# The first norm of the last layer put on by ScalarE, two sums of that layer on GpSimd

**Profile.** How to read it: one execution, slowest core, us unless ns; L and a number is a source line. 1 busy time by engine, 2 the same in 40 slices (tenths; PEclk the granted TensorE clock), 3 DMA queues, 4 the chain that set the end, 5 groups by cost and what they waited for, 6 DMA issues and landing times. The chain is left out here.

```text
span 4719.7 us, 70430 instructions
## 1 busy us (share of the span) xinstructions
PE 4300.1 (91%) x26802; PEld 2715.9 (58%) x26802; DVE 2804.7 (59%) x5658; ACT 2467.2 (52%) x4857; POOL 1436.7 (30%) x1342
## 2 busy tenths in 40 slices
PE   5899999999999999999999999999999999989375
PEld 3565656565565656565565656565565656554264
DVE  5256476665657576665657576675657566646255
ACT  1346555554646555554656555454645555465264
POOL 2440324324141424223141423224141423210233
PEclk9899999999999999999999999999999999998798
DMA  3100000000000000000000000000000000000155
GB/s 134 58 9 1 2 8 5 8 5 8 6 8 2 4 8 5 8 6 8 6 8 2 4 8 6 8 6 8 5 8 2 4 8 4 1 4 2 45 195 181
DMA packets 53891, 95.54 MB, mean 20 GB/s; under 512 B 11410, under 2 KB 30642, under 8 KB 52274
## 3 DMA queue, kind: packets, MB, share of 16 engines
q1 hardware_dynamic: 38914, 57.29, 3.7%
q10 hardware_dynamic: 7024, 21.37, 1.2%
q0 software_dynamic: 7616, 12.37, 0.9%
HBM read 35.26 MB, written 31.62 MB: 14 GB/s over the span
## 5 line engine op out<-in xcount | busy, mean ns | idle before, releaser
L975 ACT ACTIVATE probs<-st 123x512 f32<-123x512 f32 (+2 forms) x2688 | 1505.6, 602 | 1108.0 <-PE st L714 659.7
L1240 DVE TENSOR_REDUCE mpart<-rg 128x1 f32<-128x400 f32 (+1 forms) x3072 | 1615.3, 569 | 403.7 <-PE rg L814 220.3
L563 POOL TENSOR_TENSOR prob_sum<-prob_sum,probs 123x1024 f32<-123x1024 f32 (+1 forms) x384 | 931.6, 2426 | 1062.9 <-ACT probs L975 1035.8
L814 PE MATMUL rg<-k,q 128*128 128x400 f32 (+1 forms) x2048 | 737.0, 405 | 102.8 <-POOL q L602 33.6
L814 PEld LDWEIGHTS rg<-k,q 128*128 128x128 f32 x2048 | 382.4, 191 | 378.3 <-DVE mpart L1240 125.1
L718 PE MATMUL st<-q,k 128*123 128x512 f32 (+1 forms) x1664 | 542.9, 407 | 1.4 <-ACT q L1055 1.1
L755 PE MATMUL av<-probs,v 123*9 123x256 f32 (+1 forms) x6656 | 515.9, 381 | 0.0
L750 PE MATMUL av<-probs,v 123*64 123x256 f32 (+1 forms) x3328 | 450.8, 392 | 0.0
L585 POOL TENSOR_TENSOR veps<-mv,eps 128x2 f32<-128x2 f32 x96 | 18.7, 195 | 1327.8 <-DVE mv L1159 1326.4
L709 PE MATMUL st<-q_hi,ctx_hi 128*123 128x512 f32 (+1 forms) x832 | 397.8, 478 | 18.5 <-ACT probs L975 11.7
L812 PE MATMUL rg<-ctx_hi,q_hi 128*128 128x400 f32 (+1 forms) x1024 | 395.5, 415 | 5.8 <-ACT v L1012 3.0
(11 more groups left out here) (277 smaller groups left out, 6340.0 us busy)
## 6 DMA issues: line engine op xcount, KB each, us to landing
w_now<-w SPq DMA_DIRECT2D x46, 512.0 KB, 3.8
sent_rows<-q ACTq DMA_DIRECT2D x10, 1664.0 KB, 23.6
scratch<-in_ctx SPq DMA_DIRECT2D x16, 799.5 KB
h_in<-sent_rows SPq DMA_DIRECT2D x23, 256.0 KB, 3.1
w_raw<-y_rows SPq DMA_DIRECT2D x16, 256.0 KB, 5.4
x_in<-in_x SPq DMA_DIRECT2D x16, 128.0 KB, 5.1
x_keep<-xr SPq DMA_DIRECT2D x16, 128.0 KB, 1.7
w_raw<-in_w ACTq DMA_DIRECT2D x4, 512.0 KB, 7.3
```

The source lines that it names most:

```text
L563: e.tensor_tensor(prob_sum[0:n, g, :], prob_sum[0:n, g, :], probs[0:n, s % 2, :], ALU.add).then_inc(sum_done, 1)
L814: mm(o, q1[:, g, h, qs], k1[:, g, cols], start=True, stop=True).then_inc(ring_ready, 1)
L975: e.activation(probs[0:n, s % 2, half * 512:(half + 1) * 512], st[0:n, k % 3, :], ACT.Exp, scale=SCALE0 if layer == "s0" else SCALE1).then ...
L1240: e.tensor_reduce(held[:, hq, part:part + 1], bank[:, 0:MXW[part]], AX.X, ALU.max).then_inc(ring_dve, 1)
```

**Old kernel.**

| | us |
|---|---|
| time, median of 3 runs (4722.52 to 4724.36) | 4724.13 |
| profiled execution, its own time | 4721.43 |
| span of that execution | 4719.7 |
| TensorE matmuls busy | 4300.1 (91%) |
| VectorE busy | 2804.7 (59%) |
| ScalarE busy | 2467.2 (52%) |
| GpSimd busy | 1436.7 (30%) |
| granted TensorE clock, mean | 0.976 |

**Task.**

```python
x = x + layer2_attention(...)            # item rows after the third part
x = layernorm(x)                         # hb: a plain norm ahead of the last layer
h = layernorm(x) * ln1_g + ln1_b         # the first norm of the last layer
q, k, v = h @ Wq + bq, h @ Wk + bk, h @ Wv + bv
x = x + causal_attention(q, k, v) @ Wp + bp
n = layernorm(x) * ln2_g + ln2_b
x = x + mixture_of_8_experts(n)          # top 2 of 8, gate on n
```

**Modification.** Ahead of the first norm's turn, VectorE now writes only the normalised rows. After the turn features lie on partitions, so ScalarE's copy out of PSUM applies gain and offset as a per-partition scale and bias, which setup turns into columns (`gains`). The sum with the projection's bias (`hbp`) and the final sum (`x4`) become pieces of GpSimd. The weights of `ln1c` and `lnCb` go down, so that the maxima are spread anew.

```diff
-WEIGHT = { ... "ln1c": 25, ... "lnCb": 30, ... }
+WEIGHT = { ... "ln1c": 8, ... "lnCb": 25, ... }
...
-    ev[7] += [("xnT3", last)]
+    ev[7] += [("xnT3", last), ("hbp", last)]
...
+    ev[37] += [("x4", last)]
...
 # GpSimd
+                elif kind == "hbp":
+                    e.wait_ge(xn1_ready, XN1_AT["xnT3", m])
+                    e.tensor_tensor(hb[:, :, :], hb[:, :, :], bp.unsqueeze(1).broadcast_to([128, QT, D]), ALU.add).then_inc(hb_ready, 1)
+                elif kind == "x4":
+                    e.wait_ge(stats_ready, NORM_AT["lnC", m])
+                    e.tensor_tensor(x_now, x_now, hb[:, :, :], ALU.add).then_inc(x4_ready, 1)
...
 # TensorE: setup, and waits of k3 and v3 for the turned rows
+            for k, row in enumerate((g1, b1)):
+                ins = e.transpose(av0[:, k * 128:(k + 1) * 128], row, ident[:, :])
+            ins.then_inc(setup_mm, 1)
...
 # ScalarE
-                    e.copy(to[:, :], o[:, 0:T]).then_inc(ring_act, 1)
+                    if kind == "xnT3":
+                        e.activation(to[:, :], o[:, 0:T], ACT.Identity, bias=gains[:, 1:2], scale=gains[:, 0:1]).then_inc(ring_act, 1)
+                    else:
+                        e.copy(to[:, :], o[:, 0:T]).then_inc(ring_act, 1)
...
 # VectorE
+            step(e.tensor_copy(gains[:, :], av0[:, 0:256].rearrange("p (k d) -> p k d", k=2)[:, :, 0]))
...
+            def last_norm(u, x, first):
...
+                scaled(xn1, x, 1, first).then_inc(xn1_ready, 1)
...
                 elif kind == "ln1b":
+                    if m > 0:
+                        e.wait_ge(x4_ready, m)
                     link(scaled(hb, x_now, 1, ("wo1", m)))
                     statistics(hb, 1)
                 elif kind == "ln1c":
-                    gained_norm(("xnT3", m), hb, ("ln1b", m), g1, b1)
+                    last_norm(("xnT3", m), hb, ("ln1b", m))
                 elif kind == "wo3":
-                    link(e.tensor_tensor(hb[:, :, :], hb[:, :, :], bp.unsqueeze(1).broadcast_to([128, QT, D]), ALU.add))
+                    e.wait_ge(hb_ready, m + 1)
                     residual(u, hb[:, :, :], hb[:, :, :])
...
                 elif kind == "lnCb":
                     gained_norm(("xnT4", m), hb, ("lnC", m), g2, b2)
-                    e.tensor_tensor(x_now, x_now, hb[:, :, :], ALU.add).then_inc(x4_ready, 1)
```

More of the change, by code:

```diff
@@ L68 @@
 WEIGHT = {"max0": 6, "max1": 6, "max3": 7, "k1": 7, "norm0": 41, "norm1": 5, "norm3": 5, "shift0": 12,
-          "wo0": 14, "wo0b": 8, "ffn": 14, "ffnb": 8, "lnX": 10, "lnXb": 8, "wo1": 14, "ln1b": 18, "ln1c": 25, "wo3": 5,
-          "lnC": 10, "lnCb": 30, "up": 7, "ctx": 6, "q0": 7, "router": 7, "choose": 25, "place": 20, "mask": 6,
+          "wo0": 14, "wo0b": 8, "ffn": 14, "ffnb": 8, "lnX": 10, "lnXb": 8, "wo1": 14, "ln1b": 18, "ln1c": 8, "wo3": 5,
+          "lnC": 10, "lnCb": 25, "up": 7, "ctx": 6, "q0": 7, "router": 7, "choose": 25, "place": 20, "mask": 6,
           "diag1": 13, "diag3": 13, "k3lo": 13, "v3": 7}
@@ L241 @@
 UP_AT = count(("up",))
+XBO_AT, HBP_AT, X4_AT, SENT_AT = count(("xbo",)), count(("hbp",)), count(("x4",)), count(("send",))
 AV1 = [u for u in PIECES if u[0] == "av1"]
@@ L256, in l0 @@
     return (m * G0 + g) * C + c
-NSETUP, S_LR, S_FC, S_PR, NPOOL = 62, 3, 50, 59, 26
+NSETUP, S_LR, S_FC, S_PR, NPOOL = 63, 3, 50, 59, 26
 UNITS = 2 * B * T // TT + E - 1
@@ L312, in build @@
         gate_b = rows[:, 7 * 128:7 * 128 + E]
+        gains = sb("gains", [128, 2])
         m_qk = sb("m_qk", [128, H0, 128])
@@ L431, in build @@
         x4_ready = sem("x4_ready")
+        hb_ready = sem("hb_ready")
         kept = sem("kept")
@@ L575, in piece @@
                 kind, m = u[0], u[1]
+                x_now = xr[:, m % 3, :, :]
                 if kind == "xbo":
@@ L599, in piece @@
                     e.wait_ge(rs_ready, max(NORM_AT[u], 1))
+                    e.wait_ge(xbo_ready, max(XBO_AT[u], 1))
+                    if HBP_AT[u]:
+                        e.wait_ge(hb_ready, HBP_AT[u])
+                    if X4_AT[u]:
+                        e.wait_ge(x4_ready, X4_AT[u])
+                    if SENT_AT[u]:
+                        e.wait_ge(to_ready, SENT_AT[u])
                     for i, j in enumerate(POOL_SLOTS):
@@ L902, in piece @@
                 elif kind == "k3":
+                    if u[2] == 0:
+                        e.wait_ge(ring_act, ACT_AT["xnT3", m])
                     two_heads(u, wk3, xnT_h, u[2])
                 elif kind == "v3":
+                    e.wait_ge(ring_act, ACT_AT["xnT3", m])
                     project(u, xnT_h, wv3)
@@ L1139, in _ @@
             e.wait_ge(setup_mm, 4)
+            step(e.tensor_copy(gains[:, :], av0[:, 0:256].rearrange("p (k d) -> p k d", k=2)[:, :, 0]))
+            e.wait_ge(setup_mm, 5)
             step(e.tensor_copy(wfc[:, :], av1[:, :]))
-            e.wait_ge(setup_mm, 5)
+            e.wait_ge(setup_mm, 6)
             step(e.tensor_copy(wpr[:, :, :].rearrange("p m d -> p (m d)"), st[:, 2, :]))
@@ L1178, in gained_norm @@
                     e.wait_ge(ring_ready, AT[XN1[n - 2]] + 1)
-                if u[0] == "xnT3" and u[1] > 0:
-                    e.wait_ge(sent, 128 * u[1])
                 link(scaled(xn1, x, 1, first))
@@ L1183, in gained_norm @@
                 e.tensor_tensor(xn1[:, :, :], xn1[:, :, :], offset.unsqueeze(1).broadcast_to([128, QT, D]), ALU.add).then_inc(xn1_ready, 1)
+            def last_norm(u, x, first):
+                n = XN1_AT[u]
+                if n > 1:
+                    e.wait_ge(ring_ready, AT[XN1[n - 2]] + 1)
+                if u[1] > 0:
+                    e.wait_ge(sent, 128 * u[1])
+                scaled(xn1, x, 1, first).then_inc(xn1_ready, 1)
             def negmax(layer, m, g):
@@ L1208, in piece @@
                 kind, m = u[0], u[1]
-                if kind in BY_ACT or kind in ("xbo", "gap", "av0", "av1"):
+                if kind in BY_ACT or kind in ("xbo", "gap", "av0", "av1", "hbp", "x4"):
                     return
```

**Effect.** Run time stayed within half a per cent, down by 0.33%.

The changed kernel took 4710.45 us in the median (8 runs, 4706.39 to 4716.37), the kernel before 4725.14 us (8 runs, 4722.52 to 4731.49). The ratio is 0.9967 with a 95% interval of 0.9958 to 0.9977: faster by 14.7 us. The profiled execution of the changed kernel took 4713.52 us, 3.1 us over its median; that of the kernel before took 4721.43 us, 3.7 us under its median, so the two profiles lie closer together than the medians.

A forecast was written before the change was run, and what follows sets the result against it. The prediction took the kernel to be bound by TensorE, 91% busy, so only its waits could be regained. It summed 14.5 + 1.3 - 1 to about 15 us saved, giving 4709 us, range 4696 to 4721 us.

The forecast's parts named there:

- TensorE's wait behind the bias pass is worth 14 to 16 us, and nearly all of it will go: Between projection and residual: TensorE idles 1.01 us behind VectorE's bias pass; over 16 items removal gives 14 to 16 us.
- The moved maxima can move small waits by some us either way: First half: lowered weights start score maxima a few places earlier, moving small waits some us either way; not summed.
- The norm passes are not what TensorE waits for in the steady stretch: First norm's gain and offset passes on VectorE, about 0.43 us each, do not hold up TensorE in the steady stretch.
- GpSimd has slack for two more sums, unless they lengthen TensorE's wait for the diagonal copies: GpSimd takes two sums of about 0.73 us per item in its slack; the diagonal-copy wait was 31.4 us before.
- the way to a slower kernel: Moved maxima and GpSimd's extra sums lengthen the diagonal-copy wait by 2 us an item, ending near 4741 us; slower: 0.07.
- The uncovered last item gains 1.3 us: After the last item, nothing hides the chain: first norm loses about 0.9 us, the projection's sum another 0.4 us.
- Setup loses 1 us: In setup, two added turns and a small copy cost an estimated 1 us.

**Why the prediction came out right, and where it was wrong.**

The forecast was 4709 us, made up of 14.5 us for the bias pass, 1.3 us for the uncovered last item, and 1 us lost in setup; measured were 4710.45 us, a ratio of 0.9967 (0.9958 to 0.9977). That the total came so near is in good part luck: none of the three terms was measured as forecast, and a part that the sum left out, the new spread of the score maxima, was needed for the gain.

The main cause of the measured gain is that the time per item, one of the 16 batch items, fell by 1.86 us where TensorE keeps its full clock (265.86 to 264.0 us): 1.27 us at the last projection's residual, where TensorE no longer waits for VectorE's bias pass, and 0.7 us in score tiles 5 to 11 of the first attention, mostly by the lower weights that spread the score maxima anew. About 0.8 us of that was taken back by TensorE's clock. Once per item TensorE sits idle for 2.2 us until GpSimd has written its diagonal blocks of the queries (the diagonal copies); behind that wait it was granted the lower clock, 1.2 in place of 2.4 GHz, in 10 of 14 items in place of 3, and each such item took about 1.5 us longer. With only the bias sum moved to GpSimd and the two weights lowered, without the new norm and the final sum, the ratio was 0.9977 (0.9968 to 0.9986); neither of the two alone moved the time (0.9995 and 0.9998, both intervals across 1).

- **TensorE's wait behind the bias pass is worth 14 to 16 us, and nearly all of it will go**: this is the step that failed. The wait did go, in every item, and its stretch even shrank by 1.27 us in place of 1.0. But with the bias sum moved alone the kernel took 4725.9 us against 4728.5: all 14 items then had the low clock behind the wait for GpSimd's diagonal copies, at about 1.5 us each, and the mean item stayed at 266.2 us. With that idle time filled by 11 matmuls whose results are overwritten, the same kernel took 4706.8 us against 4725.7, and no item had the low clock. A wait that is removed was taken as time that is gained; the clock stood between. The forecast size appears only in company: with the weights, the norm and the final sum changed and the bias sum left on VectorE the ratio was 0.9996, and with it moved too 0.9967, about 14 us.
- **The moved maxima can move small waits by some us either way**: they were left out of the sum and were needed for it. The weights alone shortened tiles 5 to 11 by 0.55 us an item. TensorE's idle time there fell by 0.27 us only; how the rest comes about was not tested.
- **The norm passes are not what TensorE waits for in the steady stretch**: right. Beside the bias sum and the weights, the scaled copy and the final sum are worth about 0.1 us of a mean item (265.22 to 265.10, one profile each). The bias pass's length of 2.16 us beside a GpSimd sum was read rightly too: in the last two items, where no GpSimd instruction ran beside it, it took 0.42 us. The Trainium skill, in "SBUF — State Buffer", section "Who interferes with whom", says that a VectorE instruction with two SBUF inputs contends with a GpSimd instruction that reads SBUF; the trace agrees, 2.16 us with such a sum running and 0.42 us without.
- **GpSimd has slack for two more sums, unless they lengthen TensorE's wait for the diagonal copies**: the slack was there. The new sums took 0.74 us each, 0.73 forecast, and that wait stayed at 31.3 us in all (31.4 before), so the way to a slower kernel did not open.
- **The uncovered last item gains 1.3 us**: the two long waits behind a norm, 18.9 us in all before and 17.2 after, are both for the first norm, one in each of the last two items (4.1 to 3.2 us and 14.8 to 14.0 us), so each lost about the 0.9 us forecast. But in the profiled execution the last item's stretch got 2.9 us longer, at a mean clock of 0.81 in place of 0.86, so that this term came out with the wrong sign there. No single part brings that longer low stretch: with the bias sum alone moved, with the weights alone, with both, and with all but the bias sum, the last item took 171.6 to 171.8 us, as before. Whether the whole change has it in every execution stays open, since one was profiled.
- **Setup loses 1 us**: no row was given for this, and no run shows it. The first score matmul behind the setup started at 81.53 us, against 82.08 before. The first residual came 1.0 us later, but in kernels with the old setup it came anywhere from 603.9 to 608.8 us.

The low clock is told from the rows: TensorE idle for 2.2 us, then 1.2 GHz for a short stretch, then 2.4 GHz. The Trainium skill, in "TensorE: Matmul & The Clock Gate", section "Part 1: The HAM clock gate (the "warmup" mystery)", says that the throttled state is the default and that activity releases the throttle. By that rule, keeping TensorE active through the wait should keep the clock up; the run with filled idle time agrees, with 0 of 14 items at the low clock in place of 14.

Left open is why the idle 2.2 us is followed by the low clock in some items and not in others, and why the share of these items settled so that the mean item came out at 266.2 or 266.3 us in five kernels whose items without it lie between 264.6 and 265.9 us (264.6 by the kernel with the idle time filled). The items look alike up to that wait, with the low stretch and without. The figures show only that the two kernels with the idle time left in whose items last about 265.6 us in the median even with the low stretch are free of it: their mean items are 265.10 and 265.22 us.

**What to carry to other kernels.**

A steady wait of TensorE, even of 2 us, can cost its own length and a stretch at half clock behind it, and whether it does can change with any edit of the loop: read the granted clock behind each wait, item by item, before a saved wait is counted as saved time. When two parts of a change each do nothing and together gain 0.2%, look for something that fills up the item's time, as the clock did here. Filling a known idle time of TensorE with matmuls whose result is overwritten is a simple way to test for this. Here the bias sum on GpSimd with the idle time filled came to 0.9958 (0.9945 to 0.9972) of the kernel before, and the whole change without filling to 0.9967 (0.9958 to 0.9977); these intervals do not tell the two apart. Both together were not run.

**What the runs showed of the hardware that was not expected.**

- An idle time of TensorE of 2.2 us was followed by the lower clock (1.2 in place of 2.4 GHz) in 3, 7, 9, 10, 11 or 14 of 14 items, depending on edits that do not touch that place; it cost about 1.54 us each time (8.70 against 7.16 us for the score tile with the wait).
- Five kernels had mean items of 266.15 to 266.32 us, although their items at the full clock differ by up to 1.3 us.
- A 128x256 copy out of PSUM on ScalarE took 372 ns, and 565 ns with scale and bias from columns. TensorE waited for it 1.3 us in all between 600 and 4400 us, and 0.9 us for the plain copy before.
